# A two-layer window attention kernel: values moved to crossed TensorE tiles, layer-1 queries and keys beside the output projection, numerators in two PSUM banks

**Profiler page.** How to read it: one execution, slowest core, us unless ns; L and a number is a source line. 1 busy time by engine, 2 the same in 40 slices (tenths; PEclk the granted TensorE clock), 3 DMA queues, 4 the chain that set the end, 5 groups by cost and what they waited for, 6 DMA issues and landing times.

```text
span 393.5 us, 16121 instructions
## 1 busy us (share of the span) xinstructions
PE 341.3 (87%) x7132; PEld 227.6 (58%) x7132; DVE 273.7 (70%) x452; ACT 210.8 (54%) x407; POOL 163.1 (41%) x127
## 2 busy tenths in 40 slices
PE   4995699999999999989999999998499998259980
PEld 4772346766666666666676666665334774025670
DVE  0554356977977887797787788766485999952561
ACT  1216356767677576766766767743378871003120
POOL 2002347464654646536546465523002552031641
PEclk9996899999999999999999999999989999858995
DMA  8300000000000000000000000000000000000223
GB/s 233 136 0 1 2 2 4 5 3 3 6 4 3 6 3 3 3 5 4 3 6 3 3 3 6 3 3 4 2 0 2 1 0 2 0 0 0 55 73 88
DMA packets 9220, 6.74 MB, mean 17 GB/s; under 512 B 576, under 2 KB 8896, under 8 KB 9152
## 3 DMA queue, kind: packets, MB, share of 16 engines
q1 hardware_dynamic: 9152, 5.71, 5.1%
HBM read 3.61 MB, written 2.10 MB: 15 GB/s over the span
## 4 chain that ended last, share of the span: by engine, by line
PE 75%; DVE 11%; issue 5%; ACT 4%; DMA 1%; SPq 1%; POOL 1%; DVEq 0%; ACTq 0%
PE st_both L744 14%; PE bank L820 7%; PE bank L843 5%; PE bank L833 5%; PE bank L853 4%; PE st_both L690 4%; PE st_both L757 4%; PE s_both L833 4%; PE bank L809 2%; PE bank L802 2%; PE s_both L695 2%; DVE lam_r L640 2%; DVE arena L638 2%; PE st_both L953 2%; PE st_both L910 2%
## 5 line engine op out<-in xcount | busy, mean ns | idle before, releaser
L301 POOL TENSOR_TENSOR arena<-kT,mat 128x512 bf16<-128x512 f32 x64 | 65.2, 1039 | 112.8 <-ACT kT L387 112.8
L543 DVE TENSOR_REDUCE neg_max<-s_both 128x16 bf16<-128x1024 f32 x64 | 78.4, 1224 | 41.7 <-PE s_both L728 41.7
L368 ACT ACTIVATE arena<-st_both 128x1024 f32<-128x1024 f32 x64 | 65.5, 1024 | 66.1 <-PE st_both L757 64.6
L744 PE MATMUL st_both<-arena,kT 32*64 32x256 f32 x1024 | 77.8, 395 | 4.3 <-ACT arena L368 3.2
L305 POOL TENSOR_TENSOR arena<-qT,mat 128x1024 f32<-128x1024 f32 x32 | 61.1, 1910 | 0.0
L550 DVE RECIPROCAL rden<-bank 128x128 f32<-128x128 f32 x32 | 30.6, 958 | 19.2 <-PE bank L833 17.8
L820 PE MATMUL bank<-arena 128*32 128x64 f32 x2048 | 41.8, 220 | 1.2 <-issue 1.2
L744 PEld LDWEIGHTS st_both<-arena,kT 32*64 32x64 f32 x1024 | 30.5, 130 | 17.6 <-issue 7.1
L820 PEld LDWEIGHTS bank<-arena 128*32 128x32 f32 x2048 | 34.7, 110 | 2.8 <-issue 1.6
L318 POOL COPY inp_b<-inp_r 128x512 f32<-128x512 f32 x8 | 17.4, 2181 | 39.7 <-DVE inp_r L616 39.7
L387 ACT ACTIVATE kT<-bank,vec 64x256 f32<-64x256 f32 x64 | 30.0, 469 | 4.7 <-PE bank L844 3.0
(11 more groups left out here) (140 smaller groups left out, 621.5 us busy)
## 6 DMA issues: line engine op xcount, KB each, us to landing
gate<-x SPq DMA_DIRECT2D x8, 256.0 KB, 4.9
out<-o_sb SPq DMA_DIRECT2D x32, 64.0 KB
mat<-mats SPq DMA_DIRECT2D x1, 676.0 KB, 5.3
inp_b<-bmats SPq DMA_DIRECT2D x1, 672.0 KB, 6.4
mat<-mats SPq DMA_DIRECT2D x1, 128.0 KB, 2.1
vec<-vecs SPq DMA_DIRECT2D x1, 5.0 KB, 5.4
```

The lines of the kernel that those rows point to most:

```text
L301: nc.gpsimd.tensor_tensor(kbd_v[l][:, :, half], by_head(kT[l])[:, :, half], head_only[:, :, half], ALU.mult).then_inc(k_bd[l], 1)
L368: act.activation(P_row[:, v], st_both[:], ACT.Exp).then_inc(exp_done[l], 1)
L543: nc.vector.tensor_reduce(neg_max[:, :, v * 2 * QH:(v + 1) * 2 * QH], s_both[:].rearrange("p s (c k) -> p s c k", k=WTOK), AX.X, ALU.max, ...
L744: mm(st_win[rows_of[i // 2], i % 2, par], kT[l][quad[i], at_w], qbd_v[l][quad[i], :, at_w], start=par == 0, stop=False)
```

**Starting point.**

| | before |
|---|---|
| time, median of 3 runs | 399.2 us (397.58 to 400.41) |
| profiled execution, its time | 395.29 us |
| its span | 393.5 us |
| PE busy | 341.3 us (87%) |
| DVE busy | 273.7 us (70%) |
| ACT busy | 210.8 us (54%) |
| POOL busy | 163.1 us (41%) |
| granted TensorE clock, mean | 0.95 |

**Computes.**

```python
x = x + _L0(_gn(x))     # group norm, then two layers of window attention
x = x + _L1(_gn(x))     # group norm, then gated scans over rows and images

def _mhsa(x, w_qkv, b_qkv, w_o, b_o, mask):     # 128 windows of 64 tokens, 8 heads of 8
    qkv = x @ w_qkv + b_qkv
    q, k, v = jnp.split(qkv, 3, axis=-1)         # then split into heads
    scores = jnp.einsum('bqhd,bkhd->bhqk', q, k) / jnp.sqrt(jnp.float32(hd))
    if mask is not None:
        scores = scores + mask[:, None, :, :]
    attn = jax.nn.softmax(scores, axis=-1)
    out = jnp.einsum('bhqk,bkhd->bqhd', attn, v).reshape(B, S, D)
    return out @ w_o + b_o

# layer 1: _mhsa over the windows without a mask
# layer 2: roll by (-4, -4), _mhsa over the windows with the shift mask, roll back
```

**Modification.**

- Values (PE) are issued between the first half's two score products instead of after the output projection, and go to the other 64 columns of the array; ScalarE reads them from there. ScalarE copies them ahead of the first exponential instead of between the two.
- Layer-1 queries and keys (even slots) are issued ahead of the output projection, instead of after the second scores. Layer 2's stay where they were. ScalarE's copies of layer 1's wait until the projected output in the same bank has been read.
- The numerators of the two halves stand in two banks, and the denominators of each half in the bank of the other half's numerators. The second numerators wait for the first half's reciprocal. Waits between denominators and maxima products, which shared a bank, go away.
- VectorE forms max_bd between the two reciprocals instead of after both, and computes the layer-1 input in the odd slots behind the first maxima, a slot earlier than it did.

```diff
--- before.py
+++ after.py
@@ -156,12 +156,14 @@
 
         st_both, s_both = (ctx.enter_context(nc.psum_tensor(n, [128, 2, 512], f32)) for n in ("st_both", "s_both"))
         bank = [st_both[:, 0, :], st_both[:, 1, :], s_both[:, 0, :], s_both[:, 1, :]]
-        bank += [ctx.enter_context(nc.psum_tensor(f"bank{i}", [128, 512], f32)) for i in range(4, 8)]
+        bank += [ctx.enter_context(nc.psum_tensor(f"bank{i}", [128, 512], f32)) for i in range(4, 6)]
+        num_den = ctx.enter_context(nc.psum_tensor("num_den", [128, 2, 512], f32))
+        bank += [num_den[:, 0, :], num_den[:, 1, :]]
         q_ps, k_ps = bank[4][:, 0:TOK], bank[5][:, TOK:2 * TOK]
-        hc_ps = [bank[i][:] for i in (0, 1, 2, 3, 7)]
+        hc_ps = [bank[i] for i in (0, 1, 2, 3, 7)]
         y_ps, v_ps = bank[5][:, 0:TOK], bank[4][:, TOK:2 * TOK]
-        num_ps = bank[6][:, 0:TOK]
-        den_ps = bank[7][:, 0:2 * WTOK], bank[3][:, 0:2 * WTOK]
+        num_ps = num_den[:, :, 0:2 * WTOK]
+        den_ps = num_den[:, 1, 2 * WTOK:4 * WTOK], num_den[:, 0, 2 * WTOK:4 * WTOK]
         maxT_ps = bank[2][:, 0:WTOK]
 
 
@@ -379,10 +381,12 @@
                         act.activation(to[:, i, dst], y[:, src, rows], ACT.Identity,
                                        bias=bo_full[:]).then_inc(xn_ready[2], 1)
 
-            def q_k(l, n):
+            def q_k(l, n, d):
                 act.wait_ge(qk_done[l], n + 1)
                 wait(act, k_bd[l], 2 * n)
                 wait(act, st_done[l], 2 * n)
+                if l == 1:
+                    wait_unit(act, y_out, d, per=4)
                 for rows, source in zip(rows_of, other_rows):
                     act.activation(kT[l][rows, :], k_ps[source, :], ACT.Identity,
                                    bias=V["bk"][rows, :]).then_inc(k_sb[l], 1)
@@ -396,21 +400,21 @@
                 wait(act, num_done[l], n)
                 for g, rows in enumerate(rows_of):
                     to = vpad[l][rows, :]
-                    src = v_ps[rows, :].rearrange("p (s e d) -> p s e d", e=2, d=HD)
+                    src = v_ps[other_rows[g], :].rearrange("p (s e d) -> p s e d", e=2, d=HD)
                     to = bass.AP(to.tensor, to.offset + g * HD, [to.ap[0], [64, NWIN * 4], [48, 2], [1, HD]])
                     act.activation(to, src, ACT.Copy).then_inc(v_sb[l], 1)
 
             def slot(d, c, b, a):
+                if live(*b):
+                    values(*b)
                 if live(*c):
                     exp(*c, 0)
                 if live(*d) and d[0] == 1:
                     layer2_input(d[1])
-                if live(*b):
-                    values(*b)
                 if live(*c):
                     exp(*c, 1)
                 if live(*a):
-                    q_k(*a)
+                    q_k(*a, d)
             all_slots(slot)
 
 
@@ -435,7 +439,7 @@
 
             def to_base(ch):
                 act.wait_ge(base_done, ch + 1)
-                act.activation(chunk(base, ch), bank[6 + ch % 2][:], ACT.Copy).then_inc(base_sb, 1)
+                act.activation(chunk(base, ch), bank[6 + ch % 2], ACT.Copy).then_inc(base_sb, 1)
             for ch in range(CHUNKS + 2):
                 if ch < CHUNKS:
                     act.wait_ge(ig_done, ch + 1)
@@ -534,7 +538,7 @@
                     nc.vector.bn_stats(stats[:, bass.ds(n + g * PAIRS, 1), :],
                                        x2_img[:, bass.ds(n + g * PAIRS, 1), :]).then_inc(stat2_done, 1)
 
-            by_win = lambda t: t.rearrange("p (w q) -> p w q", w=NWIN)
+            by_half_unit = lambda t: t[:].rearrange("p (v q) -> p v q", v=2)
 
             def maxima(l, n, v):
                 if v == 0:
@@ -554,7 +558,7 @@
                 dve.wait_ge(num_done[l], n + 1)
                 wait_unit(dve, y_done, before(l, n))
                 dve.wait_ge(rden_done[l], 2 * n + 2)
-                nc.vector.tensor_tensor(oT[:], num_ps, rden[:], ALU.mult).then_inc(oT_done[l], 1)
+                nc.vector.tensor_tensor(by_half_unit(oT), num_ps, by_half_unit(rden), ALU.mult).then_inc(oT_done[l], 1)
 
             def max_rows(l, n, c):
                 dve.wait_ge(maxT_done[l], n + 1)
@@ -563,22 +567,23 @@
                                         ALU.mult).then_inc(max_bd_done[l], 1)
 
             def slot(d, c, b, a):
-                if live(*a) and a[0] == 1:
-                    layer1_input(a[1])
                 if live(*b):
                     maxima(*b, 0)
+                if a[0] == 2 and live(1, a[1] + 2):
+                    layer1_input(a[1] + 2)
                 if live(*d) and d[0] == 2:
                     add_residual(d[1])
                 if live(*b):
                     maxima(*b, 1)
                 if live(*c):
                     denominator(*c, 0)
-                    denominator(*c, 1)
                 if live(*b):
                     max_rows(*b, c)
                 if live(*c):
+                    denominator(*c, 1)
                     outputs(*c)
             dve.wait_ge(zeroed, 1)
+            layer1_input(0)
             all_slots(slot)
 
 
@@ -703,13 +708,12 @@
                           start=True, stop=True)
             last.then_inc(prep_pe, 1)
 
-            def maxima_banks(l, n, v, d):
+            def maxima_banks(l, n, v):
                 if v == 1:
                     wait(pe, max_done[l], 2 * n + 1)
                 else:
                     wait_unit(pe, max_done, before(l, n), per=2)
                     wait_unit(pe, max_bd_done, before(l, n))
-                    wait_unit(pe, rden_done, d, per=2)
 
             def maxima_mask(l, n, v, par):
                 w = 2 * v + par
@@ -759,13 +763,14 @@
                 if par == 1:
                     last.then_inc(st_done[l], 1)
 
-            def first_scores(c, b, d):
+            def first_scores(c, b):
 
                 if live(*c):
                     scores_wait(*c, 0)
                     score_product(*c, 0, 0)
                 if live(*b):
-                    maxima_banks(*b, 0, d)
+                    values(*b)
+                    maxima_banks(*b, 0)
                     maxima_mask(*b, 0, 1)
                 if live(*c):
                     score_product(*c, 0, 1)
@@ -775,7 +780,7 @@
                     if live(*b):
                         maxima_product(*b, 0, par)
 
-            def second_scores(c, b, d):
+            def second_scores(c, b):
 
                 if live(*c):
                     scores_wait(*c, 1)
@@ -784,7 +789,7 @@
                         score_product(*c, 1, par)
                     if live(*b):
                         if par == 0:
-                            maxima_banks(*b, 1, d)
+                            maxima_banks(*b, 1)
                         maxima_mask(*b, 1, par)
                         maxima_product(*b, 1, par)
                 if live(*c):
@@ -792,9 +797,8 @@
                     for par in range(2):
                         score_shift(*c, 1, par)
 
-            def project_out(l, n, b):
+            def project_out(l, n):
                 wait(pe, oT_done[l], n + 1)
-                wait_unit(pe, k_sb, b, per=2)
                 prev = before(l, n)
                 if prev is not None:
                     wait_unit(pe, y_out if prev[0] == 2 else {1: xn_ready[2]}, prev, per=4)
@@ -811,33 +815,36 @@
                 last.then_inc(y_done[l], 1)
 
             def weighted_values(l, n, v):
-                wait(pe, v_sb[l], n * 2 + 2)
-                wait_unit(pe, oT_done, before(l, n))
+                if v == 0:
+                    wait(pe, v_sb[l], n * 2 + 2)
+                    wait_unit(pe, oT_done, before(l, n))
+                else:
+                    wait(pe, rden_done[l], n * 2 + 1)
                 vp = vpad[l].rearrange("p (w r e c) -> p w r e c", w=NWIN, r=HEADS // 2, e=2)
                 for w in range(2 * v, 2 * v + 2):
                     for e in range(2):
                         for r in range(HEADS // 2):
-                            last = mm(num_ps[32 * r:32 * r + 32, w * WTOK:(w + 1) * WTOK], vp[:, w, r, e, :],
+                            last = mm(num_ps[32 * r:32 * r + 32, v, w % 2 * WTOK:(w % 2 + 1) * WTOK], vp[:, w, r, e, :],
                                       P_v[:, v, r // 2, w % 2, r % 2, e * WTOK:(e + 1) * WTOK],
                                       start=e == 0, stop=e == 1)
                 if v == 1:
                     last.then_inc(num_done[l], 1)
 
-            def denominators(l, n, v, b):
+            def denominators(l, n, v):
                 wait(pe, exp_done[l], 2 * n + v + 1)
                 wait_unit(pe, rden_done, before(l, n), per=2)
-                if v == 1:
-                    wait_unit(pe, max_done, b, per=2)
                 for e in range(2):
                     for r in range(4):
                         last = mm(den_ps[v][32 * r:32 * r + 32, :], den_cols[:, e, :],
                                   P_head[:, r // 2, 2 * (r % 2) + e, v], start=e == 0, stop=e == 1)
```

(32 more changed lines are left out.)

**Outcome.** Slower: a run takes 3.9% more time than it did.

The changed kernel takes 411.74 us (median of 4 runs, 409.35 to 414.57) beside 398.39 us for the kernel before (median of 4): ratio 1.0392, 95% interval 1.0337 to 1.0447. The ratios here are those on record, each with its interval; they can differ a little from the quotient of two medians, here 1.034. It is slower by about 13 us. Its profiled execution took 414.57 us, with a span of 412.8 us.

The account below looks back on a forecast made before the run. TensorE looked like the bound in the attention layers: 32 x 0.5 = 16 us gain if alone. Two other chains would hold most back, leaving -0.1 us a pair, 16 x -0.1 = -1.6 us: 398 us, range 387 to 405.

Parts of the forecast that it names:

- that values in the crossed tiles overlap the score products: Between the two first score products: values overlap the first's end; first scores end 0.1 us later, 0.5 us PE time saved.
- The two chains that hold the slot: Odd slots: second scores await the first exponential; even slots: VectorE busy to the first reciprocal; most of 16 us held back.
- the lever: First scores' end in the slot, put 0.1 us later than now; it alone moves the even slot's end.
- the second numerators' wait for the first reciprocal: Even slots: numerators that began at 162.50 now wait for the reciprocal ending at 162.58; no cost of its own given.
- "where it did": Even slot's end: unchanged despite the numerators' wait, moved by the first scores alone.
- The way to end slower: No values overlap; first scores and exponential 0.3 us later every second slot: 16 x 0.4 = 6 us, 405 us; slower 0.24.
- the earlier max_bd: VectorE: max_bd comes a reciprocal, about 0.9 us, earlier; counted in favour of the change.

**Why the prediction was wrong.**

The prediction was 398 us, in a range of 387 to 405 us; the kernel took 411.74 us, 3.9% slower than the kernel before (ratio 1.0392).

**The main cause.** The values' products, 0.61 us of TensorE time in each of 32 slots, used to run behind the output projection while ScalarE took the first exponential; the second scores, which need that exponential, began 0.11 to 0.15 us after its end, so the values hardly held them up. They now run between the two first score products, beside nothing, and everything that starts from the first scores (the exponential, the row maxima) starts about 0.45 us later in every slot. Moving the values alone in the kernel before gave 411.79 us (1.0358 times the kernel before, 1.0285 to 1.0431); the full change with the values and the layer-1 queries and keys put back gave 394.22 us (0.9894, 0.9857 to 0.9932).

**The step that failed: that values in the crossed tiles overlap the score products.** The prediction put the end of the first scores only 0.1 us later, with the values beside the end of the first product. Measured, the second product began 1.22 us into the slot instead of 0.77, 0.45 us later. With the same number of values instructions on 32 rows, the score products' own shape (half of the channels left out), they did run beside them: the second product began 0.59 us into the slot, and the kernel took 404.37 us. So being in other tiles was not enough; the values are 64x64 tiles and the score products 32x64. (The 32-row version also has smaller weights, which no run separates from the shape.) The Trainium skill states this rule in TensorEngine Tiling (Array Packing), Key Properties: changing the tiling mode, not merely the tile, drains TensorE. By that rule, these traces agree: a solid block of 0.61 us with 64 rows, an interleaved one with 32. The table of the costliest groups shows both shapes (64*64 and 32*64), so the risk could be read ahead of time.

**The two chains that hold the slot: right in the main, and they passed most of the delay on.** The prediction said that in odd slots the second scores follow the first exponential, and that in even slots VectorE's run from the first maxima to the first reciprocal sets the end. In an odd slot the exponential began 2.13 us in (1.67 before) and TensorE idled 0.49 us for it. In an even slot the first maxima's reduction began 2.26 us in instead of 1.82 (168.38 - 166.12 against 143.85 - 142.03), and from there VectorE went without an idle gap to the first reciprocal (the residual's addition behind them also needed the projected output, which ended at the same time, 169.59). In the kernel before that path was not alone: the first reciprocal waited 0.09 us for TensorE's denominators, so VectorE's run and TensorE's own were almost level. By the medians the first reciprocal ended 0.34 us later in odd slots and 0.36 us later in even ones: that is what the slots lost by the values. The prediction had the lever right and put 0.1 us on it where 0.45 was due.

**A second term, put at nothing: the second numerators' wait for the first reciprocal.** The prediction named this wait and let the even slot end "where it did". Before, the numerators began 0.07 us ahead of the reciprocal's end; now they begin 0.05 us behind it, in odd slots too. The time from that end to the next slot is 0.51 us in every kernel with the old banks and 0.64 us in every one with the new. Together, about 0.35 and 0.13 us make the slots 7.35 and 7.47 us instead of 6.85 and 7.00: 0.97 us a pair, 15.5 us over 16 pairs in the profiled executions. About 4 us of it are this wait's; in the medians of whole runs it hardly shows (411.74 us with it, 411.79 for the values' move alone without it).

**The way to end slower was named, and sized at less than half.** It was "values do not overlap at all", with the first scores 0.3 us later in every second slot (0.4 us a pair in its sum), 405 us in all. The delay was 0.45 us net (0.61 us of values and 0.11 us more before they start, less the hold for max_bd that stood there before), and in both kinds of slot, because the even slot's VectorE chain hangs on the first scores just as the odd slot's exponential does. By the prediction's own two chains that rival should have been 16 x (0.45 + 0.45) = 14.4 us. That this is close to the 13.4 us measured is in part luck: the chains passed on 0.35 us a slot, and the wait for the reciprocal, which is not in this sum, added 0.13.

**ScalarE's copies ahead of the exponential: not what delays it.** With the values moved and the copies put back behind the exponential, it began no earlier (2.13 and 2.22 us into the slot), as TensorE's scores came no earlier. They only become the limit once the values overlap: with the 32-row values they ended at 150.20 and the exponential began at 150.23.

**The new banks and VectorE's order: a gain by themselves, none beside the moved values.** With only these (and the earlier layer-1 input) the kernel took 394.22 us, 1.1% faster, at 6.73 and 6.80 us a slot: max_bd was ready before the slot began, so the second product began 0.48 us in, and that outweighed the 0.13 us of the wait. With the values between the products the earlier max_bd buys nothing, as the values end at 1.20 us in any case, and the wait remains: the same parts added to the values' move gave 413.85 us beside 411.79, at 7.37 and 7.46 us a slot instead of 7.25 and 7.34. The prediction counted the earlier max_bd and the values' overlap as if both could be had at the same place.

**The earlier layer-1 queries and keys: nothing measurable.** Put back alone they left 413.85 us (1.0404 against 1.0392 of the full change). In even slots they cover the first exponential in place of the values, but the slot's end then hangs on VectorE, at almost the same time.

**What stays open.** The first exponential of the whole stage came at 48.2 us instead of 45.6, and a few slots in each execution are 0.3 to 1 us longer than the median, in every kernel; the runs do not take these apart. Nor do they say in full why the values moved on TensorE cost a further 11 us when ScalarE copies them behind the exponential: the odd slots, 0.27 us longer, account for about 4 us.

**What to carry to other kernels.**

Work on a saturated engine has a price by its place. Behind the product that another engine waits for, it is cover for that engine's time; ahead of it, it delays the whole chain by its length, less any pause that stood there before, even if total busy time is unchanged (here 0.61 us of values made each slot about 0.35 us longer). Before counting on matmuls in other tiles to run side by side, compare their tile shapes in the profile (here 64*64 and 32*64) and look in the trace for a pair of the same two shapes that does overlap; score and maxima products do, and both are 32*64. When several moves go in together, time them one by one and then on top of each other: here the banks and VectorE's order gave -1.1% alone, the values' move +3.6% alone, and the whole change, with both and the queries and keys, +3.9%: nothing was left of the gain, as both moves worked on the same 0.3 us in front of the second product.

**What the hardware showed unexpectedly.**

Sixteen values instructions as 64x64 tiles took 0.61 us between their start and the next product's, behind the output projection as well as between two 32x64 score products in the other column halves, with no overlap in either place. The first score product took 0.59 us up to the start of the values; where a product of its own shape followed it at once, 0.48 us. The same number of instructions with 32 rows ran between the passes of the score products, and the second product began 0.63 us earlier in an even slot (0.59 instead of 1.22 us) and 0.48 us earlier in an odd one (0.72 instead of 1.20).
